# D*x and the carried part summed in the y bank before the diagonal products, with the gating on VectorE

### What is the reference?

```python
xs = x * dt[..., None]
Y_diag = jnp.einsum('bhcij,bcjhd->bcihd', Gm * L, xs)
Y_off = jnp.einsum('bckhn,bchdn,bhck->bckhd', C, states, state_decay)
D_res = D[None, None, :, None] * padl(x)
y = (Y_diag + Y_off).reshape(b, l + pad, NH, HD) + D_res
y = y * jax.nn.silu(gate)
yg = y.reshape(b, l, G, GROUP_SIZE)
var = jnp.mean(yg * yg, axis=-1, keepdims=True)
y = (yg * jax.lax.rsqrt(var + EPS)).reshape(b, l, DIN) * norm_w
return y @ out_proj_w.T
```

### What does the change do?

The tensors dx and y_sum of the step are gone, with TensorE's transposes of dx and GpSimd's two products. D of each head is laid out once on all partitions (d_b). VectorE writes D times the turned x from ps_x to ps_y right after it makes xs (seed_y), adds y_off to ps_y in place, and, when the diagonal products are added, multiplies ps_y by the gate into y. TensorE's diagonal products wait for the seed and for the added y_off; its transposes of y, which overwrite ps_x, wait for the seed of the next step. The core of the diff:

```diff
+            # sync engine, once
+                for q in range(P // HEAD_DIM):
+                    sp.dma_start(d_dram[:, :, q], params[1:GROUPS + 1, q * HEAD_DIM, PAR_D:PAR_D + 2 * HT]
+                                 ).then_inc(d_stored, 16)
...
+            sp.wait_ge(d_stored, 16 * 2)
+            sp.dma_start(d_b[:, :], d_dram.rearrange("g k q -> (g k q)").unsqueeze(0).to_broadcast([P, HEADS])
+                         ).then_inc(d_in, 16)
...
             # TensorE, once for each sequence
-                    last = nc.tensor.matmul(ps_y[:, chunk(c)], a_all[:, chunk(c)], tri[:, :], start=True, stop=True)
+                    last = nc.tensor.matmul(ps_y[:, chunk(c)], a_all[:, chunk(c)], tri[:, :], start=(c == 0),
+                                            stop=(c == CHUNKS - 1), skip_group_check=True)
...
-                def open_sum(g, s):
...
-                    if not (isinstance(g, int) and g == 0 and s == 0):
-                        pe.wait_ge(ysum_done, gate_step(b, g, s - 1))
-                    for t in range(HT):
-                        nc.tensor.matmul(ps_y[:, chunk(t)], dx[:, h, t, chunk(c)], ident[:, :], is_transpose=True,
-                                         start=(t == 0), stop=False, skip_group_check=True)
...
                         pe.wait_ge(mix_lo_done, done(b, g, s))
                         pe.wait_ge(xs_lo_done, done(b, g, s))
+                        pe.wait_ge(seed_done, seed_no(b, g, s))
+                        if c > 0:
+                            pe.wait_ge(yoff_added, received(b, g, s))
                         for j in range(HALF_HEADS):
...
                         pe.wait_ge(y_done, done(b, g, s))
                         if not is_last(last_group, s):
-                            pe.wait_ge(xs_done, done(b, g, s + 1))
+                            pe.wait_ge(seed_done, seed_no(b, g, s + 1))
                         for t in range(HT):
                             last = nc.tensor.transpose(ps_x[:, chunk(t)], y[:, chunk(t)], ident[:, :])
...
                             carry(g, s + 1)
-                            open_sum(g, s + 1)
...
             # GpSimd
-            def make_dx(h, t, made, which):
...
-                nc.gpsimd.tensor_tensor(dx[:, h, t, :], x_cm[:, h, t, :], par[:, o:o + 1].to_broadcast([P, SEQ]),
-                                        ALU.mult).then_inc(dx_done, 1)
...
-                        pool.wait_ge(ysum_done, gate_step(b, g, s))
-                        pool.wait_ge(gate_done, gate_step(b, g, s))
-
-                        pool.wait_ge(sq_done, done(b, g, s, 1))
-                        nc.gpsimd.tensor_tensor(y[:, :], y_sum[:, :], gate[:, s % 2, :],
-                                                ALU.mult).then_inc(y_done, 1)
...
             # VectorE
+                def seed_y(g, s):
+
+                    if not (isinstance(g, int) and g == 0 and s == 0):
+                        dve.wait_ge(y_done, done(b, g, s, 1))
+                    nc.vector.tensor_tensor(by_head(ps_y[:, :]), by_head(ps_x[:, :]), over_dim(d_b[:, heads(g, s)]),
+                                            ALU.mult).then_inc(seed_done, 1)
...
                     dve.wait_ge(ydiag_ready, done(b, g, s))
-                    if s % CHUNKS > 0:
-                        dve.wait_ge(yoff_done, received(b, g, s))
-                        nc.vector.tensor_tensor(y_sum[:, :], ps_y[:, :], y_off[:, :], ALU.add).then_inc(ysum_done, 1)
-                    else:
-                        nc.vector.tensor_copy(y_sum[:, :], ps_y[:, :]).then_inc(ysum_done, 1)
+                    dve.wait_ge(gate_done, gate_step(b, g, s))
+                    dve.wait_ge(sq_done, done(b, g, s, 1))
+                    nc.vector.tensor_tensor(y[:, :], ps_y[:, :], gate[:, s % 2, :], ALU.mult).then_inc(y_done, 1)
...
                                                     ALU.mult).then_inc(yoff_done, 1)
+                            dve.wait_ge(yoff_done, received(b, g, s + 1))
+                            dve.wait_ge(seed_done, seed_no(b, g, s + 1))
+                            nc.vector.tensor_tensor(ps_y[:, :], ps_y[:, :], y_off[:, :], ALU.add).then_inc(yoff_added, 1)
                         for i, tile in enumerate(steps[s]):
...
                         if not (last and s >= STEPS - 2):
                             make_xs(g, s + 2)
+                            seed_y(g, s + 2)
```

More of the change, by code:

```diff
@@ L93, in layer_kernel @@
     cum_dram = nc.dram_tensor("cum_rows", [HEADS, CUM_ROWS, SEQ], BF16, kind="Internal").ap()
+    d_dram = nc.dram_tensor("d_heads", [GROUPS, 2 * HT, P // HEAD_DIM], F32, kind="Internal").ap()
     with ExitStack() as ctx:
@@ L138, in layer_kernel @@
         xs_lo = sb("xs_lo", [P, HALF_CH], BF16)
-        dx = sb("dx", [P, 2, HT, SEQ])
         xd = sb("xd", [P, HALF_CH])
@@ L158, in layer_kernel @@
         a_b = sb("a_b", [P, HEADS])
+        d_b = sb("d_b", [P, HEADS])
         ssq = sb("ssq", [P, STEPS])
@@ L210, in layer_kernel @@
         x_turned, xs_done, xs_hi_done, xs_lo_done = sem("x_turned"), sem("xs_done"), sem("xs_hi_done"), sem("xs_lo_done")
-        dx_done = sem("dx_done")
+        d_stored, d_in, seed_done = sem("d_stored"), sem("d_in"), sem("seed_done")
         xd_done = sem("xd_done")
-        yoff_ready, yoff_done = sem("yoff_ready"), sem("yoff_done")
+        yoff_ready, yoff_done, yoff_added = sem("yoff_ready"), sem("yoff_done"), sem("yoff_added")
         ds_ready, state_done = sem("ds_ready"), sem("state_done")
         state_decayed = sem("state_decayed")
-        ydiag_ready, ysum_done, y_done, sq_done = sem("ydiag_ready"), sem("ysum_done"), sem("y_done"), sem("sq_done")
+        ydiag_ready, y_done, sq_done = sem("ydiag_ready"), sem("y_done"), sem("sq_done")
         y_turned, yt_hi_done, yt_lo_done = sem("y_turned"), sem("yt_hi_done"), sem("yt_lo_done")
@@ L309, in par_no, with seed_no @@
             return g + (b * (GROUPS + 1) + 2)
-        def dx_no(b, g, k):
-            return g * (2 * HT) + (b * 2 * HT * GROUPS + HT + k)
         def bg_no(b, g, c):
             return g * CHUNKS + (b * GROUPS * CHUNKS + c + 1)
+        def seed_no(b, g, s):
+            return g * STEPS + (b * GROUPS * STEPS + s + 1)
         def gate_step(b, g, s):
@@ L362, in _ @@
             sp.dma_start(part[:, :, :], x_in[0].rearrange("(c p) n -> p c n", p=P)).then_inc(x_loaded, 16)
+            with nc.allow_non_contiguous_dma("one D of each head"):
+                for q in range(P // HEAD_DIM):
+                    sp.dma_start(d_dram[:, :, q], params[1:GROUPS + 1, q * HEAD_DIM, PAR_D:PAR_D + 2 * HT]
+                                 ).then_inc(d_stored, 16)
             for dst, src in ((ident[:, :], ident_in), (tri[:, :], tri_in), (ids[:, :], expert_ids),
@@ L672, in _ @@
                     first_tile(i)
-                open_sum(0, 0)
                 def body(g, last_group):
@@ L1052, in _ @@
             pool.sem_inc(xs_lo_done, CREDIT)
-            pool.sem_inc(y_done, CREDIT)
-            def make_dx(h, t, made, which):
-                pool.wait_ge(conv_done, made)
-                o = PAR_D + which * HT + t
-                nc.gpsimd.tensor_tensor(dx[:, h, t, :], x_cm[:, h, t, :], par[:, o:o + 1].to_broadcast([P, SEQ]),
-                                        ALU.mult).then_inc(dx_done, 1)
             nc.gpsimd.memset(minus_half[:, :], -0.5)
@@ L1091, in lo_xs @@
                     nc.gpsimd.tensor_tensor(xs_lo[:, :], xs[:, :], xs_hi[:, :], ALU.subtract).then_inc(xs_lo_done, 1)
[L1093 to L1111, removed]
                 pool.wait_ge(cum_exps, 2 * b + 2)
@@ L1151, in body @@
                                                     ALU.pow).then_inc(rstd_done, 1)
[L1153 to L1156, removed]
                         if c == CHUNKS - 1 and next_tiles(s, last):
@@ L1241, in take_params @@
                 if not isinstance(g, int) or g >= 0:
-                    dve.wait_ge(dx_done, dx_no(b, g, 0))
                     dve.wait_ge(ring_free, g * (len(RING_G) - STEPS) + (
@@ L1266, in sum_out @@
                                                in1=acc[:, c, :], op0=ALU.mult, op1=ALU.add).then_inc(acc_done, 1)
-            for q in (mix_done, mix_lo_done, xs_done, yt_lo_done):
+            for q in (mix_done, mix_lo_done, xs_done, yt_lo_done, y_done):
                 dve.sem_inc(q, CREDIT)
@@ L1362, in _ @@
                 make_xs(0, 0)
+                dve.wait_ge(d_in, 16)
+                seed_y(0, 0)
                 make_mix(0, 0)
@@ L1393, in _ @@
                 make_xs(0, 1)
+                seed_y(0, 1)
                 def body(g, last):
```

### Where does the old version spend its time?

The page is one execution under the profiler, slowest core; times in us unless marked ns, Lnnn a source line. Parts: engine busy times, 40 slices in busy tenths (PEclk is TensorE's granted clock), DMA queues, the critical chain, the costliest instruction groups (busy, mean ns, idle before and its releaser), DMA issues.

```text
span 1867.1 us, 33017 instructions
## 1 busy us (share of the span) xinstructions
PE 1754.8 (94%) x10664; PEld 1364.6 (73%) x10792; DVE 1338.5 (72%) x1945; ACT 1429.0 (77%) x2146; POOL 1108.0 (59%) x968
## 2 busy tenths in 40 slices
PE   5799999999999999998778999999999999999976
PEld 4577777777777777776556777777777777777754
DVE  6667677777777777776676776777777777777665
ACT  4788888888888888887147888888888888888851
POOL 3456666566666666664335666666656676666541
PEclk9999999999999999999789999999999999999987
DMA  4112221222212122111321221212122221212110
GB/s 141 62 53 75 69 68 46 80 66 77 69 46 82 67 68 74 48 51 47 96 89 47 69 76 51 74 69 74 43 78 69 74 69 46 95 54 68 47 57 23
DMA packets 48827, 124.15 MB, mean 66 GB/s; under 512 B 15136, under 2 KB 15648, under 8 KB 40336
## 3 DMA queue, kind: packets, MB, share of 16 engines
q1 hardware_dynamic: 48784, 123.60, 20.1%
HBM read 120.39 MB, written 2.88 MB: 66 GB/s over the span
## 4 chain that ended last, share of the span: by engine, by line
PE 44%; issue 15%; POOL 15%; DVE 11%; ACT 10%; DMA 3%; SPq 1%; POOLq 0%; ACTq 0%; DVEq 0%
PE ring L504 11%; PE ring L506 10%; PE ring L505 10%; POOL wg_lo L1049 4%; POOL tile_lo L1041 4%; DVE conv L1228 4%; DMA load_raw<-w_out 3%; PE ps_s L687 3%; PE ps_y L695 2%; PE ps_s L648 2%; POOL xs_lo L1091 2%; POOL dx L1059 2%; ACT L830 1%; ACT wo_hi L813 1%; PE ps_x L641 1%
## 5 line engine op out<-in xcount | busy, mean ns | idle before, releaser
L1228 DVE SCALAR_TENSOR_TENSOR conv<-ring,par,conv 128x511 f32<-128x511 f32 (+2 forms) x480 | 358.0, 747 | 49.5 <-ACT conv L820 37.3
L1041 POOL TENSOR_TENSOR tile_lo<-tile_raw,tile_hi 128x512 fp32r<-128x512 f32 x162 | 207.2, 1287 | 197.1 <-ACT tile_hi L793 197.1
L1129 POOL TENSOR_TENSOR y<-y_sum,gate 128x512 f32<-128x512 f32 x128 | 165.4, 1292 | 245.8 <-DVE y_sum L1383 219.1
L504 PE MATMUL ring<-xn_hi,tile_hi 128*128 128x512 f32 x648 | 269.5, 416 | 10.7 <-DVE conv L1228 5.0
L1410 DVE TENSOR_TENSOR yt_lo<-ps_x,yt_hi 128x512 fp32r<-128x512 f32 x128 | 88.5, 691 | 239.8 <-ACT yt_hi L976 239.8
L506 PE MATMUL ring<-xn_hi,tile_lo 128*128 128x512 f32 x648 | 256.9, 396 | 0.0
L505 PE MATMUL ring<-xn_lo,tile_hi 128*128 128x512 f32 x648 | 256.1, 395 | 0.0
L504 PE MATMUL ring<-wg_hi,xn_hi 128*128 128x512 f32 x536 | 220.4, 411 | 2.7 <-POOL wg_lo L1049 2.0
L504 PE MATMUL ring<-wo_hi,yt_hi 128*128 128x512 f32 x512 | 207.2, 405 | 13.3 <-DVE yt_lo L1410 13.3
L1359 DVE TENSOR_TENSOR mix_lo<-ps_diff,mix_hi 128x1024 bf16<-128x1024 f32 x128 | 156.5, 1223 | 84.5 <-ACT mix_hi L937 84.4
L1049 POOL TENSOR_TENSOR wg_lo<-load_raw,wg_hi 128x512 fp32r<-128x512 f32 x136 | 175.6, 1315 | 64.8 <-ACT wg_hi L801 62.6
(11 more groups left out here) (179 smaller groups left out, 4485.4 us busy)
## 6 DMA issues: line engine op xcount, KB each, us to landing
tile_raw<-w_xbc SPq DMA_DIRECT2D x160, 256.0 KB, 2.7
load_raw<-w_gate SPq DMA_DIRECT2D x32, 1024.0 KB, 4.9
load_raw<-w_out SPq DMA_DIRECT2D x32, 1024.0 KB, 4.9
part<-x_in SPq DMA_DIRECT2D x2, 1024.0 KB, 6.0
rows_rhs<-cum_rows SPq DMA_DIRECT2D x128, 6.0 KB
rows_lhs<-cum_rows SPq DMA_DIRECT2D x128, 6.0 KB
load_raw<-w_base SPq DMA_DIRECT2D x2, 1024.0 KB, 4.9
x_cm<-x_in SPq DMA_DIRECT2D x2, 1024.0 KB, 5.3
```

Of the source, the lines that this page charges most:

```text
L504: nc.tensor.matmul(dst, lh, rh, start=(k == 0), stop=False)
L1041: nc.gpsimd.tensor_tensor(tile_lo[:, slot, :], tile_raw[:, slot, :], f(tile_hi[:, slot, :]), ALU.subtract).then_inc(tile_lo_done, 1)
L1129: nc.gpsimd.tensor_tensor(y[:, :], y_sum[:, :], gate[:, s % 2, :], ALU.mult).then_inc(y_done, 1)
L1228: ins = nc.vector.scalar_tensor_tensor(out=total[:, d:SEQ], in0=ring[:, bank, 0:SEQ - d], scalar=par[:, o + 3 - d:o + 4 - d], in1=total[:, ...
```

### What were the times without the change?

| | |
|---|---|
| time, median of 3 | 1867.54 us |
| profiled execution, time | 1869.35 us |
| profiled execution, span | 1867.1 us |
| PE busy | 1754.8 us (94%) |
| DVE busy | 1338.5 us (72%) |
| ACT busy | 1429.0 us (77%) |
| POOL busy | 1108.0 us (59%) |
| granted TensorE clock, mean | 0.978 |

### Did it help?

The kernel now needs 2.1% more time.

The kernel after takes 1909.95 us (median of four runs, 1908.88 to 1910.53) beside 1869.74 us for the kernel before on the same chip (median of four, 1867.49 to 1875.63): a ratio of 1.0212, 95% interval 1.0197 to 1.0228. It is slower by 40 us. The granted TensorE clock hardly moved (0.978 before, 0.977 after).

The account below looks back on a forecast made before the run. The prediction took TensorE to set the pace: 1867.5 us, less 54 for the dx transposes, plus 9 for new waits and the D gather, gives 1822.5 us. It predicted 1822 us, range 1794 to 1862.

Parts of the forecast that it names:

- TensorE set the pace before: In the kernel's body: TensorE sets the pace, its PE rows showing only 0.8 and 2.4 us idle over 600 us.
- The transposes are worth about 0.42 us a step: Four f32 transposes of dx leave TensorE in each of 128 steps: 0.42 us taken, between 0.36 and 0.60 us.
- So 54 us are gained, as long as VectorE stays ahead of TensorE: Over the kernel, what leaves TensorE is gained if VectorE stays ahead: 54 us, bounds 46 and 77 us.
- The 9 us charged for the start and for the waits: Added for TensorE's two tight new waits, worst in steps opening a half, and the D gather at the start: 9 us.
- VectorE's new work fits, because TensorE's two new waits have room: TensorE's waits for seed_done (2.7 us against 3.6 us) and yoff_added (add ends 10 us after y_sum) fit with little room.
- The way to slower, VectorE's chain as the pace: VectorE's chain becomes the pace; half its added 152 us shows as TensorE waits: 22 us more, 1890 us; slower 0.12.

### Why was the prediction wrong?

The main cause: VectorE's add of y_off into the y bank costs 52 us, because it stands in a loop of waits through VectorE and ScalarE that, with the change, is slower than TensorE. The loop runs from VectorE's taps (three operations of the convolution over each tile) through ScalarE's silu of that tile, exp of the masks, xs_hi, gate, yt_hi, square and mix_hi to VectorE's mix_lo, y_off and the next step's taps. The add stands between y_off and the taps and puts 0.73 us into the loop in 96 of 128 steps. With the add left out, and TensorE's wait for it, the kernel took 1857.5 us instead of 1910 us. The wait alone was 16.4 us, and the chain of work that ended last with the whole change was 40% ScalarE and 25% VectorE against 5% TensorE. The gating on VectorE is not the cause: the kernel without the add has it too, and it took 4.5 us less than the kernel that has only the seed of the change, with the gating left on GpSimd.

- **TensorE set the pace before: right.** It had 94% busy time and the largest share of the chain that ended last, 44%. Taking a square of 0.83 us off ScalarE's stretch of the loop left the kernel before at 1868.9 us.
- **The transposes are worth about 0.42 us a step: right in size, where TensorE sets the pace.** With the seed on VectorE, and y_off and the gating as before, two steps in which TensorE hardly waited fell from 15.52 to 15.07 us and from 12.45 to 11.99 us.
- **So 54 us are gained, as long as VectorE stays ahead of TensorE: wrong.** With only the seed of the change, and so no transposes of dx, the kernel took 1862 us, 6 us less than before. The loop through ScalarE and VectorE lay just below TensorE's pace: a group of eight steps took 103.7 us before, and no kernel here with the transposes gone took less than 102.6 us. Two steps of a group, in which ScalarE also prepares output weights, even became longer by 0.7 and 0.4 us, since TensorE had to wait for the loop there. So the 16 groups gave some 15 us instead of 54, and the start took about 6 us of these: the gather of D held VectorE's first operation back from 6.2 to 12.2 us (to 11.05 us with the whole change). The 9 us charged for the start and for the waits covered little more than the start.
- **VectorE's new work fits, because TensorE's two new waits have room: this is the step that failed.** The prediction looked at the waits that the diff adds to TensorE, and these did stay small: 16.4 us for the added y_off and 8.0 us for the seed, over the whole run. It did not ask who else waits behind the add on VectorE's list. ScalarE does: its silu waits for the taps that follow the add, 242 us in all instead of 162 us, and its list carries the delay back to VectorE. TensorE lost the time at a wait that it already had: its output products waited for yt_lo, which VectorE makes from ScalarE's yt_hi, 57.3 us instead of 13.3 us.
- **The way to slower, VectorE's chain as the pace: right in direction, not in its reason.** It was priced as half of 152 us of added work, which gave 1890 us; VectorE's busy time rose by 115 us. Work alone does not decide: with TensorE's transposes of dx kept, and the add and the gating on VectorE, VectorE was busy for 1378 us and the kernel took 1902 us; with the seed and the gating on VectorE and no add, it was busy for 1396 us and the kernel took 1857.5 us.
- **Once the add was in, taking the dx transposes away gained nothing, and the 128 seeds cost nothing.** With the transposes kept, no seeds, and the add and the gating moved, a group took 106.01 us; with the whole change 106.02 us. VectorE's wait for ScalarE's exp was 79.9 us in the first and 18.2 us in the second, so the seeds of 0.69 us largely fill that wait.

The mechanism is tied down from the other end as well. With the whole change, moving ScalarE's square behind mix_hi, with the same operations on every engine, brought 1910 us down to 1875 us; the same move in the kernel before changed nothing (1868.9 us). Why the 1875 us are not less is shown in part: VectorE's acc, the sum of the output, which stands right ahead of mix_lo, stretched in that kernel from 0.74 to 1.79 us in 14 of 64 cases.

Moving the add behind the diagonal products helped by 12 us only (1898 us). It then delayed the gating, xs and seed behind it, and with them ScalarE's xs_hi (35 us of waits instead of 3) and TensorE's transposes of y (30 us instead of 8); and the gating, which then read both inputs from SBUF, stretched by some 17 us in all. Where in this order an add would be free was not found.

### What carries over to other kernels?

When the busiest engine is relieved, ask how far below it the next loop lies, and follow it through all engines that work in order, not only through the waits that the diff adds to the busiest one: here TensorE could give 1 us in 104. An operation added to an engine with 28% idle time is free only if its place in the order lies in that idle time. Right ahead of something that another engine waits for, the add cost three quarters of its length (0.55 of 0.73 us); the seeds, placed where VectorE waited anyway, cost next to nothing (106.01 and 106.02 us a group without and with them). To test such a loop, shorten it at an engine that the change did not touch.

### What did the runs show of the hardware?

Two of VectorE's operations, acc (the sum of the output) and a gating, stretched when both inputs lay in SBUF and GpSimd was at work on SBUF as they began, by up to more than their own length. In the kernel with the whole change and ScalarE's square moved behind mix_hi, acc took 1.79 us where its median is 0.74 us; it began at 477.01 us, beside this operation of GpSimd:

```profile
476.97 1.29 POOL L1045 TENSOR_TENSOR wg_lo<-load_raw,wg_hi 128x512 fp32r<-128x512 f32 x1 [1.76 <-ACT wg_hi L797]
```

GpSimd's ended at 478.26 us, acc 0.54 us later. The kernel in which the add stands behind the diagonal products shows the condition. There the gating reads y_sum from SBUF in 96 steps and ps_y from PSUM in 32 (shortest, median and longest in ns, first and last start in us):

```profile
L1351 DVE TENSOR_TENSOR y<-y_sum,gate x96: 691/693/1612, 97.0 to 1835.3; 128x512 f32<-128x512 f32 x96
L1351 DVE TENSOR_TENSOR y<-ps_y,gate x32: 679/686/692, 82.2 to 1799.6; 128x512 f32<-128x512 f32 x32
```

Of the 96, 30 stretched: GpSimd was at work when each of them began, and at none of the other 66. The same gating never stretched where one input came from PSUM, though GpSimd was at work at the start of 14 of the 32. The Trainium skill, "SBUF — State Buffer", section "SBUF: two separate sides", says that VectorE with two SBUF inputs and GpSimd reading SBUF lock a shared port pair against each other for a whole instruction. By that rule acc would wait for the end of wg_lo, and the trace agrees in the main: acc ended 0.54 us after it, a little less than its own 0.74 us. With the whole change, which takes work from GpSimd, acc's median fell from 892 to 744 ns and its 64 operations from 59.5 to 48.9 us; what these 10 us of VectorE's time are worth in the kernel's time, no run here shows.
